# The bias of a second attention as a 16-bit product of turned deviations, with parts of the stage in another order

### What is the reference?

```python
def _L1_xattn_ref(encoder_seq, decoder_seq, Wq, bq, Wk, bk, Wv, bv, ln_gamma, ln_beta):
    q = (decoder_seq @ Wq.T + bq).reshape(B, T_dec, N_HEADS, D_HEAD)
    k = (encoder_seq @ Wk.T + bk).reshape(B, T_enc, N_HEADS, D_HEAD)
    v = (encoder_seq @ Wv.T + bv).reshape(B, T_enc, N_HEADS, D_HEAD)
    kv = jnp.einsum('bthd,bthe->bhde', k, v)
    att = jnp.einsum('bqhd,bhde->bqhe', q, kv) * scale
    return layer_norm(att.reshape(B, T_dec, D_MODEL) + decoder_seq, ln_gamma, ln_beta)
...
x = x + jnp.tanh(g_xattn[1]) * _L1_xattn_ref(ctx_1024, _layernorm(x), ...)
x = x + jnp.tanh(g_ffn[1]) * _L1_ffn_ref(_layernorm(x), ...)   # router, top 2 of 8 experts
```

### What does the change do?

The bias product becomes one 16-bit matmul per tile. VectorE writes each token's deviation as a 16-bit high part into columns 0 and 64, and the rest into column 32, of a 128x128 block that is otherwise zero (`dev_cols`). TensorE turns the four blocks of a batch with a product by the 16-bit identity, ScalarE reads the result out once as `dev_rows`, and the bias is the product of `dev_rows` with `kvb_pair`: the 16-bit high part of the bias row in partitions 0 to 63, its low part in 64 to 127. VectorE makes that low part. The diagonals go.

The order changes too: statistics of all batches before the first scaling, beta of batch 1 ahead of it; the router's first turn between the halves of the last attention, and its read-out before the last squares; the low rows of batch 1 behind the picks and row words; the counts ahead of the last batch's low rows, with 19 instead of 25 clock-keeping products behind them.

```diff
@@ -220,7 +220,8 @@
         logits_sb = [lg, work[:, 2048:2048 + TT * E].rearrange("p (t e) -> p t e", t=TT)]
 
         kvm = row_arena[:, 2096:4144].rearrange("p (b c e) -> p b c e", b=B, c=DC)
-        kvb = row_arena[:, 1068:2092].rearrange("p (b d) -> p b d", b=B)
+        kvb_pair = row_arena[:, 1068:1580].bitcast(F16).rearrange("p (b d) -> p b d", b=B)
+        kvb_unused = row_arena[:, 1580:2092].rearrange("p (k d) -> p k d", k=2)
         late_ctxT, late_bias = (row_arena[:, at:at + 512] for at in (1068, 1580))
         ctxT1 = late_ctxT.rearrange("p (c s) -> p c s", c=DC)
         kv1_bias = late_bias.rearrange("p (w d) -> p w d", w=2)
@@ -240,7 +241,8 @@
         router_xlnT = last_place[:, 2048:4096].rearrange("p (k c s) -> p k c s", k=2, c=DC)
         scaled = raw[:, :, :].rearrange("p k (t d) -> p k t d", t=TB)
 
-        diag = work[:, 0:1024].rearrange("p (k t r) -> p k t r", k=2, t=TB)
+        dev_cols = work[:, 0:512].bitcast(F16).rearrange("p (k t r) -> p k t r", k=2, t=TB)
+        dev_rows = work[:, 512:1024].bitcast(F16).rearrange("p (k t r) -> p k t r", k=2, t=TB)
         squares_out = work[:, 1024:1024 + TB * D].rearrange("p (t d) -> p t d", t=TB)
         kvm_mean = places[:, 0, 0:B * DC].rearrange("p (b c) -> p b c", b=B)
         plus_half = places[:, 1, TT - TB:TT]
@@ -382,6 +384,7 @@
         gather_at_ready = per_layer("gather_at_ready")
         turn_taken = sem("turn_taken")
         gate_sums_done = sem("gate_sums_done")
+        dev_turned, bias_split = gate_sums_done, sums_ready
         wides_ready = sem("wides_ready")
         half_picked, weight_picked = per_layer("half_picked"), per_layer("weight_picked")
         down_done, y_read, y_ready = (per_layer(n) for n in ("down_done", "y_read", "y_ready"))
@@ -525,7 +528,8 @@
         def half_of(h):
             return slice(h * S // 2, (h + 1) * S // 2)
 
-        MID_NORMS = [0, 1, 2, 4, 3, 5, 8, 6, 9, 7, 10, 11]
+        DEV_READ = (10, 12, 14, 15)
+        MID_NORMS = [0, 1, 2, 3, 4, 5, 8, 6, 9, 7, 10, 11]
 
         def norm1(kind, b):
 
@@ -1453,10 +1457,20 @@
                     for c in range(DC):
                         nc.tensor.matmul(attended_ps(TB * b + t), xlnT[:, b % 2, c, t * P:t * P + P], kvm[:, b, c, :], start=t % 2 + c == 0, stop=False)
 
+            def deviations_turned(b):
+
+                pe.wait_ge(bias_split, b + 3)
+                if b:
+                    pe.wait_ge(act_setup, DEV_READ[b - 1])
+                for t in range(TB):
+                    m = nc.tensor.matmul(bank[6][:, t * P:t * P + P], dev_cols[:, b % 2, t, :], ident16[:, :], start=True, stop=True)
+                m.then_inc(dev_turned, 1)
+
             def bias1(b):
-                pe.wait_ge(act_setup, (10, 12, 14, 15)[b])
+                pe.wait_ge(act_setup, DEV_READ[b])
+                pe.wait_ge(bias_split, 3 if b < 2 else B + 3)
                 for t in range(TB):
-                    nc.tensor.matmul(attended_ps(TB * b + t), diag[:, b % 2, t, :], kvb[:, b, :], start=False, stop=t % 2 == 1).then_inc(proj_done, 1)
+                    nc.tensor.matmul(attended_ps(TB * b + t), dev_rows[:, b % 2, t, :], kvb_pair[:, b, :], start=False, stop=t % 2 == 1).then_inc(proj_done, 1)
 
             def router_turn1(b, h):
 
@@ -1471,7 +1485,7 @@
                 m.then_inc(router_tp_done, 1)
 
             def router_logits1(b, h):
-                keep_clock(bank[7], 1)
+                keep_clock(bank[7], 2 if b == B - 1 else 1)
                 pe.wait_ge(router_xlnT_ready, half_no(b, h))
                 for t in range(2 * h, 2 * h + 2):
                     i = TB * b + t
@@ -1482,16 +1496,19 @@
             for h in range(2):
                 turned1(0, h)
             for b in range(B):
+                if b:
+                    deviations_turned(b)
                 for h in range(2):
                     attention1(b, h)
+                    if b == B - 1:
+                        router_turn1(0, h)
                 if b == 0:
+                    deviations_turned(0)
                     folded_bias(2)
                 if b < B - 1:
                     for h in range(2):
                         turned1(b + 1, h)
                 bias1(b)
-            for h in range(2):
-                router_turn1(0, h)
             for b in range(B):
                 for h in range(2):
                     router_logits1(b, h)
@@ -1508,11 +1525,10 @@
                 m.then_inc(pe_setup, 1)
 
             rows_low(B - 2)
-            keep_clock(bank[7], 2)
+            keep_clock(bank[7], 3)
+            router_counts(1, 0, TT)
             rows_low(B - 1)
-            keep_clock(bank[7], 2)
-            router_counts(1, 0, TT)
-            keep_clock(bank[6], 25)
+            keep_clock(bank[6], 19)
             row_table(1)
             keep_clock(bank[6], 20)
             ffn(1)
@@ -1733,11 +1749,11 @@
 
                 act.wait_ge(pe_setup, 11 + first // 2 * 3)
                 for b in range(first, first + 2):
-                    m = nc.scalar.activation(kvb[:, b, :], kv_ps[first // 2][:, b % 2 * D:b % 2 * D + D], ACT.Copy, scale=-1.0 / D, accum_out=kvb_mean[:, b:b + 1])
+                    m = nc.scalar.activation(kvb_unused[:, b % 2, :], kv_ps[first // 2][:, b % 2 * D:b % 2 * D + D], ACT.Copy, scale=-1.0 / D, accum_out=kvb_mean[:, b:b + 1])
                 m.then_inc(centring, 1)
                 act.wait_ge(centring, 3 + first // 2 * 3)
                 for b in range(first, first + 2):
-                    m = nc.scalar.activation(kvb[:, b, :], kv_ps[first // 2][:, b % 2 * D:b % 2 * D + D], ACT.Identity, bias=kvb_mean[:, b:b + 1])
+                    m = nc.scalar.activation(kvb_pair[:, b, :], kv_ps[first // 2][:, b % 2 * D:b % 2 * D + D], ACT.Identity, bias=kvb_mean[:, b:b + 1])
                 m.then_inc(act_setup, 1)
 
             folded_out(0)
@@ -1750,14 +1766,12 @@
                     m = nc.scalar.activation(dst[:, t, :], src[:, t, :], ACT.Identity, bias=mid_shift[:, i, t:t + 1], scale=mid_rstd[:, i, t:t + 1])
                 return m
 
-            def deviations(b):
-
-                act.wait_ge(rstd1_ready, rstd1_count(0, b))
+            def deviations_out(b):
+
+                act.wait_ge(dev_turned, b + 2)
                 if b >= 2:
                     act.wait_ge(proj_done, TT + TB * (b - 1))
-                for t in range(TB):
-                    m = nc.scalar.activation(diag[:, b % 2, t, :], ident, ACT.Copy, scale=mid_shift[:, b, t:t + 1])
-                m.then_inc(act_setup, 1)
+                nc.scalar.activation(dev_rows[:, b % 2, :, :].rearrange("p t r -> p (t r)"), bank[6][:, :], ACT.Copy).then_inc(act_setup, 1)
 
             def attended_squares(b, h):
 
@@ -1803,22 +1817,22 @@
             halves(read_out1, 0)
             folded_bias_out(0)
             folded_out(2)
-            deviations(0)
+            deviations_out(0)
             folded_out(3)
             halves(read_out1, 1)
             halves(attended_squares, 0)
-            deviations(1)
+            deviations_out(1)
             folded_bias_out(2)
             halves(read_out1, 2)
             halves(attended_squares, 1)
-            deviations(2)
+            deviations_out(2)
             halves(read_out1, 3)
             halves(attended_squares, 2)
-            deviations(3)
+            deviations_out(3)
             halves(norm_router, 0)
+            halves(router_read_out, 0)
             halves(attended_squares, 3)
             nc.scalar.activation(minus_ident, ident, ACT.Copy, scale=-1.0)
-            halves(router_read_out, 0)
             router_high(0)
             router_read_out(1, 0)
             norm_router(1, 0)
@@ -2333,6 +2347,7 @@
 
             dve.wait_ge(late_in, 16 * 8)
             second_keys()
+            link(V.memset(dev_cols[:, :, :, :], 0.0))
             link(V.tensor_scalar(gamma, gamma, gates[:, 1:2], None, ALU.mult))
             link(V.tensor_scalar(beta, beta, gates[:, 1:2], None, ALU.mult))
 
@@ -2365,6 +2380,22 @@
                 variance1(0, b)
                 dve.wait_ge(var1_ready, MID_NORMS.index(norm1(0, b)) + 1)
                 V.tensor_scalar(mid_shift[:, norm1(1, b), :], mid_rstd[:, norm1(0, b), :], EPS, None, ALU.mult)
+
+            def split_deviations(b):
+
+                dve.wait_ge(rstd1_ready, rstd1_count(0, b))
+                if b >= 2:
+                    dve.wait_ge(dev_turned, b)
+                link(V.tensor_copy(dev_cols[:, b % 2, :, 0:P:P // 2], mid_shift[:, b, :].unsqueeze(2).broadcast_to([P, TB, 2])))
+                V.tensor_tensor(dev_cols[:, b % 2, :, 32:33], mid_shift[:, b, :].unsqueeze(2), dev_cols[:, b % 2, :, 0:1], ALU.subtract).then_inc(bias_split, 1)
+
+            def split_bias(first):
+
+                dve.wait_ge(act_setup, 8 if first == 0 else 13)
+                for b in range(first, first + 2):
+                    low = kvb_pair[P // 2:P, b, :]
```

(14 more changed lines are left out.)

### What does the profiler show before the change?

One profiled execution on the slowest core, in us unless ns is written; L12 is line 12 of the kernel. 1 busy time (PEld: TensorE's weight loads), 2 busy tenths in 40 slices (PEclk: granted clock), 3 DMA queues, 4 the chain that ended last, 5 costly groups with the idle time before them and its releaser, 6 DMA issues.

```text
span 666.6 us, 20779 instructions
## 1 busy us (share of the span) xinstructions
PE 645.3 (97%) x7454; PEld 562.7 (84%) x7454; DVE 426.0 (64%) x980; ACT 452.7 (68%) x1150; POOL 304.6 (46%) x219
## 2 busy tenths in 40 slices
PE   8899998999999999999999999999999999999994
PEld 4456786987899999989999898858999999999994
DVE  6799766498797666565544559867975444444442
ACT  3668868453998877777666388728986665666661
POOL 1004436447265554555553313212666555555542
PEclk9899999999999999999999999889999999999998
DMA  8919103280998677899865299756564444544542
GB/s 288 321 25 314 42 33 97 59 291 25 306 238 169 114 172 202 202 255 200 217 119 108 33 375 380 256 214 144 106 82 84 79 80 74 81 75 73 80 52 31
DMA packets 106712, 101.63 MB, mean 152 GB/s; under 512 B 53019, under 2 KB 92069, under 8 KB 105718
## 3 DMA queue, kind: packets, MB, share of 16 engines
q1 hardware_dynamic: 91110, 79.21, 40.5%
q0 software_dynamic: 14976, 20.58, 19.3%
q10 hardware_dynamic: 528, 0.52, 0.2%
HBM read 62.74 MB, written 26.26 MB: 134 GB/s over the span
## 4 chain that ended last, share of the span: by engine, by line
PE 86%; DVE 6%; POOL 3%; ACT 1%; issue 1%; DMA 1%; SPq 0%; POOLq 0%; DVEq 0%; ACTq 0%
PE bank L1331 11%; PE bank L1332 10%; PE bank L1333 10%; PE bank L1344 10%; PE bank L1345 10%; PE bank L1346 10%; PE bank L1454 2%; POOL weights L861 2%; PE bank L1212 2%; PE bank L1213 1%; PE bank L1214 1%; PE bank L1193 1%; PE bank L974 1%; PE bank L1195 1%; PE bank L1194 1%
## 5 line engine op out<-in xcount | busy, mean ns | idle before, releaser
L1702 ACT ACTIVATE work<-bank,b_cols 128x128 f32<-128x128 f32 x624 | 178.2, 383 | 128.9 <-PE bank L1333 128.5
L1331 PE MATMUL bank<-x_arena,weights 128*128 128x128 f16 x1248 | 213.0, 219 | 2.0 <-issue 1.6
L1333 PE MATMUL bank<-x_arena,weights 128*128 128x128 f16 x1248 | 213.1, 219 | 0.0
L1332 PE MATMUL bank<-x_arena,weights 128*128 128x128 f16 x1248 | 213.0, 219 | 0.0
L2217 DVE TENSOR_TENSOR work<-work 128x512 f16<-128x512 f32 x156 | 100.9, 688 | 156.3 <-ACT work L1710 156.0
L1344 PE MATMUL bank<-weights,work 128*128 x624 | 170.2, 273 | 1.0 <-issue 0.6
L1345 PE MATMUL bank<-weights,work 128*128 x624 | 170.1, 273 | 0.0
L1346 PE MATMUL bank<-weights,work 128*128 x624 | 170.1, 273 | 0.0
L1331 PEld LDWEIGHTS bank<-x_arena,weights 128*128 x1248 | 122.0, 98 | 3.3 <-issue 1.9
L1332 PEld LDWEIGHTS bank<-x_arena,weights 128*128 x1248 | 122.0, 98 | 0.8
L1333 PEld LDWEIGHTS bank<-x_arena,weights 128*128 x1248 | 122.0, 98 | 0.0
(11 more groups left out here) (248 smaller groups left out, 1054.6 us busy)
## 6 DMA issues: line engine op xcount, KB each, us to landing
weights<-in_L_ffn_W SPq DMA_DIRECT2D x76, 256.0 KB, 6.3
raw<-in_L_ffn_W SPq DMA_DIRECT2D x44, 256.0 KB
split_dram<-row_arena SPq DMA_DIRECT2D x12, 512.0 KB, 5.6
weights<-split_dram SPq DMA_DIRECT2D x3, 2048.0 KB, 16.3
token_rows<-row_arena SPq DMA_DIRECT2D x1, 2072.0 KB, 7.5
weights<-in_L_ffn_sW SPq DMA_DIRECT2D x8, 256.0 KB, 6.8
x_sum<-x_arena SPq DMA_DIRECT2D x4, 512.0 KB, 3.9
x_arena<-in_L_ffn_b SPq DMA_DIRECT2D x2, 1024.0 KB, 6.5
```

What stands on the lines that cost most here:

```text
L1331: nc.tensor.matmul(o, w1_at[f][c][0].block(), hi, start=c == 0, stop=False)
L1332: nc.tensor.matmul(o, w1_at[f][c][0].block(), lo, start=False, stop=False)
L1333: m = nc.tensor.matmul(o, w1_at[f][c][1].block(), hi, start=False, stop=c == DC - 1)
L1702: m = nc.scalar.activation(hid[:, k, f * P:f * P + P], h_ps[k][half][:, g * P:g * P + P], ACT.Gelu, bias=b1_cols[n][:, f, bass.ds(e, 1)], ...
```

### What were the times without the change?

| | |
|---|---|
| time, median of 3 | 666.3 us (665.75 to 674.96) |
| profiled execution: its time, its span | 668.67 us, 666.6 us |
| TensorE matmul busy | 645.3 us (97%) |
| VectorE, ScalarE, GpSimd busy | 426.0, 452.7, 304.6 us |
| chain that ended last | TensorE 86%, VectorE 6%, GpSimd 3% |
| mean granted TensorE clock | 0.989 |

### What was predicted before the run?

The prediction took TensorE to lead until the last batch's squares, then ScalarE, VectorE and TensorE alternately. Row stores were to pass on 1.5 to 2.3 us: 666.3 - 2 = 664.3 us, 8 times in 10 between 660.8 and 667.3.

### Did it help?

Slower: a run takes 0.8% more time than it did.

The changed kernel takes 673.13 us (median of 21 runs, 670.66 to 675.66) against 666.47 us before (median of 21); the ratio is 1.008, 95% interval 1.0057 to 1.0103. It is slower by 0.8%, within the 2% that the prediction had given 0.95, where the prediction said 664.3 us with a range up to 667.3. The profiled execution of the kernel before took 668.67 us, 2.2 us above its median, so the two traces lie 4.1 us apart where the medians lie 6.7 us apart.

What follows compares the result with a forecast made beforehand.

Steps and rivals of the forecast that it cites:

- Each bias: TensorE, end of the second attention: bias plus turn 0.65 instead of 1.73 us per batch, freeing 4.3 us in all.
- The read-out of the deviations: ScalarE, per batch: one read-out of about 0.55 us replaces 1.27 us of diagonals, 2.8 us less in all.
- The low rows moved behind the picks: VectorE: 1.22 us leaves the front of the picks, mostly into the 1.94 us wait for counts; worth about 0.7 us.
- The router's first read-out: ScalarE: its router series starts about 1.5 us earlier, through the earlier read-outs and router turn.
- TensorE's freed time: Before the router: 4.3 us freed on TensorE, of which little reaches the end.
- let the picks start 1.5 us sooner: VectorE, behind the router: picks start 1.5 us sooner and the places about 2.2 us.
- half clock as the way to a slower kernel: TensorE waiting for picks: 19 filling products take 8.2 instead of 4.1 us, giving about 669 us; over 2% slower 0.03.
- ScalarE's saved time: ScalarE, second attention: 0.7 us less per batch, 2.8 us in all, from replacing the diagonals by one read-out.
- alternate in the chain of waits: Behind the squares of the last batch, ScalarE, VectorE and TensorE take turns leading; before them TensorE leads.
- scaling of batch 1 about 0.4 us sooner: VectorE, packed until about 425 us, gains only about 0.4 us by this scaling.
- The splitting: VectorE takes on roughly 2.8 us of it; moved statistics and beta fill the 3.54 us idle before the first scaling.

### Why was the prediction wrong?

**The main cause.** The 16-bit bias made TensorE finish the attention sooner, but the router that follows could not start sooner by as much; TensorE stood idle for 2.16 us, its granted clock fell from 1.0 to 0.5 three microseconds later, and it stayed there from 417 to 437 us. The router goes through the tokens in eight halves of a batch; at 0.5 a half took 2.88 instead of 1.5 us, so VectorE's expert picks came 6.83 us later, counted from the first statistics of the stage. Every run of the changed kernel had a mean clock between 0.975 and 0.983, where 17 of 19 runs of the kernel before had 0.990 to 0.996. With nine unread products in the idle stretch the clock stayed up and the median was 667.32 instead of 673.13 us; with a similar wait (1.96 us) added to the kernel before, and nothing else, that kernel went from 666.66 to 677.57 us, of which the longer wait itself is some 1.4 us. The change of order alone took 665.61 us, the 16-bit bias alone 677.49 us.

**What was forecast and came true.** Each bias was to fall from 1.73 to 0.65 us with its turn: starts in the trace give 0.44 + 0.23 = 0.67. The read-out of the deviations was to take about 0.55 instead of 1.27 us: it took 0.63. The low rows moved behind the picks were to win about 0.7 us between picks and places: that stretch went from 7.36 to 6.46 us. The router's first read-out was to start about 1.5 us sooner: it started 1.6 us sooner (26.94 against 28.53 us behind the first statistics). And most of TensorE's freed time was not to reach the end, which VectorE paces: in the run with the idle stretch filled, the chain of waits runs along VectorE for 19 us, from the scaling of batch 1 on.

**The step that failed.** The forecast took freed TensorE time for time that merely costs nothing, and let the picks start 1.5 us sooner; they started 6.83 us later. It did name half clock as the way to a slower kernel, but put it behind the picks, at the 19 unread products ahead of the row table (669 us). In fact those products ran at full clock (4.26 us), and the clock fell some 24 us earlier, in the router stage, where a half pays 1.4 us. The reading that was missing follows from the forecast's own terms: TensorE was to need 4.3 us less up to the router, and ScalarE's read-outs for the router were to start only 1.5 us sooner. The difference had to appear as idle time on TensorE, just ahead of the router with its 8-column products. In the traces TensorE was ready for the router 3.2 us sooner (25.41 against 28.65 us behind the first statistics), the router started 1.6 us sooner, and the idle stretch grew from 0.53 to 2.16 us. ScalarE's saved time did not help: its normalisation of batch 0 waited 2.76 us for VectorE's shift, and the read-out for the router stood behind it.

The forecast also passed over who led there: it let ScalarE, VectorE and TensorE alternate in the chain of waits (the chain of work that ended last) behind the squares of the last batch. In the trace of the kernel before, the first 18.7 us of that are TensorE alone, from the first router logits through the low rows to the counts (start us, us, what):

```profile
416.41 1.06 PE bank L1479 x8
...
434.59 0.50 PE bank L1147 x15
```

The logits were done at 427.6 us there, 0.2 us before VectorE came to the picks, so a longer router had almost nothing to hide behind.

**A smaller step that missed.** VectorE was to reach the scaling of batch 1 about 0.4 us sooner; it came 1.33 us later. The splitting took, by starts in the timeline, 1.83 + 0.29 + 0.32 + 1.34 = 3.8 us with a 0.48 us wait for the bias row inside it, not 2.8 us; and with the statistics moved forward nothing was left to cover GpSimd's root behind the first scaling, which cost a wait of 1.18 us (1.19 us in the kernel with the order alone changed). Together 3.78 + 1.18 - 3.54 (the old idle time) = 1.4 us. With the idle stretch filled by unread products this scaling came 1.46 us later than before; the 1.13 us of low rows that no longer stand in front of the picks brought that back to 0.3 us at the picks. So even with the clock held through the router the kernel was no faster than before (ratio 1.003, 1.0005 to 1.0056).

**What gave some back.** From the picks to the first tile of the expert stage the kernel won 22.33 - 20.34 = 2.0 us: 0.9 by the order of counts and low rows, and 1.1 between the table and the first tile, where before 20 unread products took 6.2 us, partly at half clock, and now 4.5.

**What stays open.** Three of ten runs with the filled stretch still took about 671.3 to 672.2 us at a mean clock near 0.98; no trace of them was taken, so where the clock fell in them is not shown. The same holds for the two other of the 19 runs of the kernel before, which took 674.7 and 675.9 us at 0.981. Nor is it shown what else brings the clock down: in the kernel before it fell for some 3 us at 427 us, 11 us behind an idle stretch of only 0.53 us, while the router's 8-column products ran out.

### What carries over to other kernels?

Before lightening an engine, find who releases its next stage: if that does not move by as much, the saving turns into idle time, and on TensorE idle time ahead of a light stage can cost far more than its length (here 2.16 us of it cost 5.8 us). Look at the granted clock by the microsecond behind every new wait, fill the wait with unread products if the clock falls, and only then judge the change. Work that moves to another engine must be priced there, waits included; here VectorE paced the stage up to the picks once the clock was held.

### What did the runs show of the hardware?

Idle stretches of 2.16 us (changed kernel) and 1.96 us (wait added to the kernel before) were each followed by half clock two to three microseconds after the work had resumed (with 3.81 us of idle time, in the run of the 16-bit bias alone, about as it resumed), and the clock then stayed at 0.5 for about 20 us (24 us in the last) although TensorE's matmuls were busy in every microsecond of it by the profile's count; it rose again while the float32 products of the low rows ran. How long it stayed down differed with the work behind the stretch: in the changed kernel with its first stretch filled, one of 1.93 us ahead of the counts was followed by only some 3 us at 0.5, where low rows and unread products of 256 and 512 columns ran in place of the router's 8-column ones. An idle stretch of 1.35 us at that place, in the run of the order alone, was followed by none.

The Trainium skill, page "TensorE: Matmul & The Clock Gate", section "What's actually happening", says that the gate goes by how busy TensorE has been recently. The traces agree as far as the fall behind idle time goes, since the same stage held 1.0 with its idle time down to 0.21 us; they differ for the 20 us at 0.5, in which the matmuls were busy by the profile's count. What surprised was the ratio: about 2 us without matmuls cost some 6 us in one kernel and 11 in the other.
